# Attention and mixture of experts in one block, with the handover, the routing table and the combination rewritten

**Profiler page.** The page is one execution under the profiler, slowest core; times in us unless marked ns, Lnnn a source line. Parts: engine busy times, 40 slices in busy tenths (PEclk is TensorE's granted clock), DMA queues, the critical chain, the costliest instruction groups (busy, mean ns, idle before and its releaser), DMA issues.

```text
span 690.9 us, 13079 instructions
## 1 busy us (share of the span) xinstructions
PE 643.7 (93%) x3644; PEld 521.9 (76%) x3644; DVE 573.7 (83%) x933; ACT 395.8 (57%) x568; POOL 346.7 (50%) x434
## 2 busy tenths in 40 slices
PE   3799999999999997999999999999999999999890
PEld 2466656666566624999999999999999999999880
DVE  5378899999999885887889989989899899895773
ACT  4577788878788773112265565565665665654100
POOL 5367878877787640064223534633435424212544
PEclk9999999999999999999999999999999999999995
DMA  6463444343443610302979999999999999963767
GB/s 205 130 199 108 130 129 131 115 141 116 145 129 117 221 64 28 127 1 65 253 226 308 290 305 285 288 305 294 285 298 297 297 294 288 296 207 104 248 210 273
DMA packets 90846, 137.34 MB, mean 199 GB/s; under 512 B 11096, under 2 KB 51032, under 8 KB 90816
## 3 DMA queue, kind: packets, MB, share of 16 engines
q1 hardware_dynamic: 83456, 112.84, 53.1%
q0 software_dynamic: 7360, 24.12, 10.5%
HBM read 99.70 MB, written 20.97 MB: 175 GB/s over the span
## 4 chain that ended last, share of the span: by engine, by line
PE 54%; DVE 4%; DMA 1%; issue 1%; POOL 0%; ACT 0%; POOLq 0%; DVEq 0%; ACTq 0%
PE ps_h L1404 12%; PE ps_h L1405 12%; PE ps_h L1406 12%; PE ps_y L1421 6%; PE ps_y L1422 6%; PE ps_y L1423 6%; DMA xt<-ys 1%; DVE x L1324 1%; PE ps_y L1431 1%; DVE x_lo L1147 1%; DVE g_f L1160 0%; DVE g_hi L1165 0%; DVE top_i L1198 0%; DVE xt L50 0%; DVE g_lo L1167 0%
## 5 line engine op out<-in xcount | busy, mean ns | idle before, releaser
L1404 PE MATMUL ps_h<-x_hi,w_hi 128*128 128x256 f32 x744 | 210.6, 283 | 2.0 <-DVE x_lo L1147 2.0
L1405 PE MATMUL ps_h<-x_lo,w_hi 128*128 128x256 f32 x744 | 210.1, 282 | 0.0
L1406 PE MATMUL ps_h<-x_hi,w_lo 128*128 128x256 f32 x744 | 209.2, 281 | 0.0
L1404 PEld LDWEIGHTS ps_h<-x_hi,w_hi 128*128 128x128 f32 x744 | 134.4, 181 | 3.8 <-DVE x_lo L1147 2.2
L1405 PEld LDWEIGHTS ps_h<-x_lo,w_hi 128*128 128x128 f32 x744 | 134.2, 180 | 1.2
L1406 PEld LDWEIGHTS ps_h<-x_hi,w_lo 128*128 128x128 f32 x744 | 134.9, 181 | 0.0
L683 PE MATMUL ps_o<-probs,v_t 128*128 128x512 f32 x256 | 120.1, 593 | 0.0
L1013 POOL DMA_INDIRECT ys<-y_sb,slots_out x46 | 50.5, 1099 | 88.2 <-ACT y_sb L1089 74.2
L524 DVE TENSOR_REDUCE qmax<-ps_max 128x2 fp32r<-128x1024 f32 x64 | 78.3, 1224 | 17.1 <-PE ps_max L639 14.8
L86 DVE TENSOR_TENSOR w_lo<-w_f,w_hi 128x1408 fp32r<-128x1408 f32 x50 | 79.0, 1617 | 1.1 <-ACT w_hi L75 0.3
L1078 ACT ACTIVATE silu<-ps_h 128x256 f32<-128x256 f32 (+1 forms) x93 | 33.7, 371 | 78.7 <-PE ps_h L1406 77.7
(11 more groups left out here) (148 smaller groups left out, 1182.3 us busy)
## 6 DMA issues: line engine op xcount, KB each, us to landing
w_f<-in_L_ffn_w_dram SPq DMA_DIRECT2D x46, 704.0 KB, 4.3
w_f<-in_L_ffn_w_dram SPq DMA_DIRECT2D x23, 512.0 KB, 4.8
xt<-x_rows SPq DMA_DIRECT2D x184, 64.0 KB
xd<-in_x_dram SPq DMA_DIRECT2D x64, 128.0 KB, 2.6
kd<-in_ctx_dram SPq DMA_DIRECT2D x64, 128.0 KB, 2.6
xt<-ys SPq DMA_DIRECT2D x12, 512.0 KB, 5.7
w_f<-in_L_ffn_w_dram SPq DMA_DIRECT2D x23, 192.0 KB, 5.9
k_rows<-in_ctx_dram SPq DMA_DIRECT2D x64, 64.0 KB, 2.0
```

The costliest lines, as they stand in the source:

```text
L1404: nc.tensor.matmul(acc, hi[:, c, cols], x_hi[b][:, c, :], start=c == 0, stop=False)
L1405: nc.tensor.matmul(acc, hi[:, c, cols], x_lo[b][:, c, :], start=False, stop=False)
L1406: last = nc.tensor.matmul(acc, lo[:, c, cols], x_hi[b][:, c, :], start=False, stop=c == KC - 1)
```

**Old kernel.**

| what | value |
|---|---|
| median of 3 runs | 692.52 us (691.81 to 692.8) |
| the profiled execution's own time | 692.92 us |
| its span in the trace | 690.9 us |
| TensorE matmul busy | 643.7 us (93%) |
| TensorE weight load busy | 521.9 us (76%) |
| VectorE busy | 573.7 us (83%) |
| ScalarE busy | 395.8 us (57%) |
| GpSimd busy | 346.7 us (50%) |

**Computes.**

```python
def reference(x, ctx, lengths, gate_w, w1, w2, w3, sw1, sw2, sw3):
    q = layernorm(x)                                   # (4, 512, 512): 8 heads of 64 channels
    s = SCALE * log(lengths)[:, None, None, None]
    p = softmax(s * einsum('bhdq,bhdk->bhqk', heads(q), heads(ctx)), axis=-1)
    x = x + einsum('bhqk,bhdk->bhdq', p, heads(ctx)).reshape(x.shape)
    t = layernorm(x).reshape(2048, 512)
    top, idx = top_k(sigmoid(t @ gate_w.T), 2)         # gate_w (8, 512)
    top = 2.5 * top / (sum(top, -1, keepdims=True) + 1e-20)
    combine = sum(one_hot(idx, 8) * top[..., None], axis=1)
    y = einsum('eth,ehd->etd', silu(t @ w1[e]) * (t @ w3[e]), w2)   # hidden size 352
    routed = einsum('etd,te->td', y, combine)
    shared = silu(t @ sw1) * (t @ sw3) @ sw2
    return x + (routed + shared).reshape(x.shape)
```

**Patch.**

1. Both stages are in one block, and each engine goes on from attention to experts without a common stop. The last pieces of attention are put into the experts' streams. The last two normalised tiles are turned by TensorE (`turn_tile`), no longer by transfers; their additions to x1 are on VectorE. The shared weights are loaded and split in iterations 2 and 3.
2. The logits are made as four matmuls that each write a different group of 32 output partitions (`ps_l`); a matmul with `gate_sum` adds the four and turns them. Scores are made in two parts: 12 tiles, then 4. `g_hi` of the early groups is on ScalarE.
3. The table holds the row number alone, in 4 pieces rather than 8, and its entries are made on VectorE. Weights are applied in the combination at the end, by two multiply-adds on VectorE for each tile; GpSimd adds nothing there. The combination has 12 buffers rather than 6.
4. The shared expert has 4 groups ahead of the routed ones and 4 behind. The first routed group's gathered rows are turned by TensorE (`turn_rows`).

```diff
@@ attention, end
-        step(NT - 1, 0, 1, NT // 2 - 1)
-        weights_low(0)
-        step(NT - 1, 1, 1, NT // 2 - 1)
-        turn_sums(NT - 1, 1)
-        normalize(NT - 1)
-        weights_low(1)
-        tile_turn(NT - 3, 1)
-        tile_stats(NT - 1)
-        tile_turn(NT - 2, 0)
-        dve.wait_ge(whi_made, 4)
-        weights_low(2)
-        tile_turn(NT - 1, 1)
...
@@ experts, VectorE
         def combine(tiles):
 
             for t in tiles:
-                dve.wait_ge(S["both_summed"], t + 1)
+                dve.wait_ge(both_landed[t % NZ], 16 * (t // NZ + 1))
                 if 2 * NA <= t < NT - 2:
                     dve.wait_ge(S["y_taken"], 2 * NX + t + 1)
-                nc.vector.tensor_tensor(x1[:, t, :], x1[:, t, :], both[t % NZ][:, 0, :],
-                                        ALU.add).then_inc(S["combined"], 1)
+                nc.vector.scalar_tensor_tensor(x1[:, t, :], both[t % NZ][:, 0, :], weight_f[:, 0, t:t + 1], x1[:, t, :],
+                                               ALU.mult, ALU.add).then_inc(S["plane_added"], 1)
+                dve.wait_ge(S["plane_added"], t + 1)
+                nc.vector.scalar_tensor_tensor(x1[:, t, :], both[t % NZ][:, 1, :], weight_f[:, 1, t:t + 1], x1[:, t, :],
+                                               ALU.mult, ALU.add).then_inc(S["combined"], 1)
...
             if at(s, NA + NX, 0):
-                combine((2, 3))
+                combine(range(0, 5))
             if at(s, NA + NX, 1):
-                combine((7, 8, 9))
-
+                combine(range(5, 10))
+            if at(s, NA + NX, 2):
+                combine(range(10, NT))
+
+        head = keep["dve"]
+        head["add_last"](NT - 2)
+        split_x(-NA, -NA % 2)
+        head["tile_turn"](NT - 4, 0)
+        head["turn_sums"](NT - 1, 0)
+        head["tile_stats"](NT - 2)
+        head["turn_sums"](NT - 1, 1)
+        head["normalize"](NT - 1)
+        head["add_last"](NT - 1)
+        head["tile_stats"](NT - 1)
         nc.vector.memset(ones_b[:, :], 1.0).then_inc(S["consts_set"], 1)
-        for s in range(-NA, 2 - NA):
-            split_x(s, s % 2)
-        scores()
-        slot_weights()
+        head["tile_turn"](NT - 3, 1)
+        dve.wait_ge(first["q_low"], NH)
+        split_x(1 - NA, (1 - NA) % 2)
+        scores(0)
+        scores(1)
+        choose()
         for m in range(MH):
-            hidden(0, m)
-        places()
+            hidden_product(0, m)
+            hidden_low(0, m)
         steps(dve, step)
...
@@ experts, TensorE
-        late = T // L - dims["early_logits"]
-        for n, q in enumerate(range(dims["early_logits"], T // L)):
+        def logits(q):
+
+            pe.wait_ge(first["xt"], min((q + 1) * (L // P), NT - 2))
+            if q == 3:
+                pe.wait_ge(S["xt_last"], 2)
+            if q >= 2:
+                pe.wait_ge(S["logits_made"], q - 1)
             for c in range(KC):
-                last = nc.tensor.matmul(ps_y[n % 2][0:E, :], gate_t[:, c, :], xt[:, c, bass.ts(q, L)], start=c == 0,
-                                        stop=c == KC - 1)
+                last = nc.tensor.matmul(ps_l[c * 32:(c + 1) * 32, q % 2, :], gate_t[:, c, :], xt[:, c, bass.ts(q, L)],
+                                        start=True, stop=True)
             last.then_inc(S["logits_ready"], 1)
...
+        def turn_tile(n, b):
+
+            pe.wait_ge(first["x_hat"], NT - 1 + n)
+            for c in range(KC):
+                last = nc.tensor.transpose(ps_y[n][:, bass.ts(c, P)], x_hat[b][:, c:L:KC], ident[:, :])
+            last.then_inc(S["tile_turned"], 1)
+
+        def turn_rows():
+
+            pe.wait_ge(x_landed[0], 32)
+            for j in range(2):
+                for c in range(KC):
+                    last = nc.tensor.transpose(ps_l[:, j, bass.ts(c, P)], x_rows[:, j, c:L:KC], ident[:, :])
+                last.then_inc(S["rows_turned"], 1)
...
-        up(-NA, -NA % 2, [0, 1])
-        count_ranks()
+        pe.wait_ge(first["row"], NH)
+        logits(0)
+        logits(1)
+        up(-NA, -NA % 2, [0])
+        pe.wait_ge(first["numer"], NH)
+        pe.wait_ge(first["sums"], NH)
+        turn_tile(0, 2)
+        logits(2)
+        turn_tile(1, 0)
+        turn_logits(0)
+        logits(3)
+        up(-NA, -NA % 2, [1])
+        turn_logits(1)
         up(-NA, -NA % 2, [2])
...
@@ build
-    dims = {"B": B, "C": C, "L": L, "T": T, "E": E, "H": H, "routed_scale": 2.5, "early_logits": 3,
-            "shared_first": 5}
+    dims = {"B": B, "C": C, "L": L, "T": T, "E": E, "H": H, "routed_scale": 2.5,
+            "shared_first": 4}
...
-        for stage in (attention_block, experts_block):
+        block = common.enter_context(nc.Block("layer"))
+        for name, stage in (("attention", attention_block), ("experts", experts_block)):
             with ExitStack() as ctx:
-                stage(nc, ctx, dims, dram, keep)
+                stage(nc, ctx, block, sem_of(name), dims, dram, keep)
```

More of the change, by code:

```diff
@@ L155, in attention_block @@
     x1_landed = sem("x1_landed")
-    x_landed = [sem(f"x_landed{p}") for p in range(2)]
+    x_landed = [sem(f"head_x_landed{p}") for p in range(2)]
     k_landed = [sem(f"k_landed{p}") for p in range(2)]
@@ L274, in _ @@
         load(3, 1)
+        for n, w in enumerate((dram["sw1"], dram["sw3"], dram["sw2"])):
+            load_part(sp, weights, n, w, w_landed[n])
         for i in range(4, 6):
@@ L282, in _ @@
                 store(k * 2 + b, b, b)
[L284 to L288, removed]
+        for t in range(NT - 4, NT - 2):
+            store(t, t % 2, t % 2)
+        for t, b in ((NT - 2, 2), (NT - 1, 0)):
+            sp.wait_ge(xhat_made, t + 1)
+            sp.dma_start(xn_rows[bass.ts(t, P), :], x_hat[b][:, :]).then_inc(last_stored, 16)
         sp.wait_ge(pad_stored, 32)
@@ L464, in _ @@
         step(NT - 2, 1, 0)
-        weights_high(0)
         step(NT - 1, 0, 1)
[L467 to L483, removed]
+        keep["act"] = {"numerators": numerators, "tile_norm": tile_norm, "tile_copy": tile_copy}
     @block.vector
@@ L488, in _ @@
         nc.vector.memset(ones_f[:, :], 1.0)
+        nc.vector.memset(gate_t[:, :, :], 0.0)
         for b in range(2):
@@ L558, in tile_turn @@
         def tile_turn(t, b):
[L559 to L562, removed]
+            dve.wait_ge(blocks_landed, 64 * (t + 1))
             if not isinstance(t, int) or t >= 1:
@@ L600, in step, with weights_low @@
                 values(i + 1, 1 - b, turns + b)
+        def weights_low(part):
+            dve.wait_ge(whi_made, part + 1 + part // 2)
+            split_low(nc, weights, part, 0, wlo_made, nc.vector)
         for i in range(4):
             step(i, 0, i % 2, i // 2)
+            if i == 3:
+                weights_low(1)
             step(i, 1, i % 2, i // 2)
+            if i >= 2:
+                weights_low(2 * i - 4)
         with dve.Fori(0, (NT - 6) // 2) as k:
@@ L728, in _, with experts_block @@
             step(i, 1, i % 2, i // 2)
[L730 to L736, removed]
-                                        stop=c == KC - 1)
-            last.then_inc(logits_ready, 1)
-def experts_block(nc, ctx, dims, dram, keep):
+    keep["heads"] = NH
+    keep["done"] = {"row": row_made, "k_low": klo_made, "q_low": qlo_made, "weighed": pv_done, "numer": numer_made,
+                    "sums": sums_turned, "x_hat": xhat_made, "xt": xt_made, "xn": xhat_stored, "xn_last": last_stored, "pad": pad_stored,
+                    "high": whi_made, "low": wlo_made}
+    keep["x_hat"] = x_hat
+def experts_block(nc, ctx, block, sem, dims, dram, keep):
     T, L, E, H = dims["T"], dims["L"], dims["E"], dims["H"]
@@ L761, in ps @@
         return ctx.enter_context(nc.psum_tensor(name, shape, dt))
-    def sem(name):
-        return ctx.enter_context(nc.semaphore(name))
     x1, xt, ident, ones_f = keep["x1"], keep["xt"], keep["ident"], keep["ones_f"]
[L767 to L773, removed]
+    gate_t, gate_sum, logits_t = keep["gate_t"], keep["gate_sum"], keep["logits_t"]
+    x_rows, weights, x_hat = keep["x_rows"], keep["weights"], keep["x_hat"]
+    NH, first = keep["heads"], keep["done"]
     x_hi = [sb(f"x_hi{b}", [P, KC, GROUP], F32R) for b in range(2)]
@@ L843, in experts_block @@
-    place_at = [y_sb[j // 2][j % 2][:, 0:CH * 2 * NX].rearrange("p (k g) -> p k g", g=2 * NX) for j in range(4)]
-    NB = len(row_at)
+    dst_table = sb("dst_table", [P, 2 * NX], U32)
+    y_sb = [[sb(f"y_sb{p}{j}", [P, L]) for j in range(2)] for p in range(2)]
+    for half in ("hi", "lo"):
+        weights[half].append([sb(f"w{n}_{half}1", [P, c, f], F32R)
+                              for n, c, f in ((1, KC, H), (3, KC, H), (2, MH, L))])
+    w_hi, w_lo = weights["hi"], weights["lo"]
+    both = [xt[:, c, 0:2 * L].rearrange("p (j l) -> p j l", j=2) for c in range(4)]
@@ new lines, in experts_block @@
+    both += [x_rows[:, 2 * c:2 * c + 2, :] for c in range(2)]
+    both += [pair_of(f[:, :, :]) for f in weights["f"]]
```

(115 more changed lines are left out.)

316 lines of the change are left out of this document (168 added, 148 removed).

**After the run.** The kernel now needs 1.7% less time.

The changed kernel took 680.07 us (median of 4 runs, 679.04 to 681.75) where the kernel before took 692.16 us beside it: a ratio of 0.983, 95% interval 0.9805 to 0.9855, so 12.1 us less. Sampled once more later it took 681.26 us against 692.9 us, a ratio of 0.9854 (0.9813 to 0.9896). The profiled execution of the changed kernel took 679.04 us, with a span of 677.3 us.

The account below looks back on a forecast made before the run. TensorE was taken to bound both stages, busy 337.87 of 340 us among the groups, so time could come only from its two idle places: 692.5 - 10 (handover) - 5.5 (tail) = 677.0 us, range 669 to 684.

Parts of the forecast that it names:

- the handover: Between attention and the first up product: a gain of 14.5 us, less losses, of which 10 us remain.
- the tail: After the last hidden part: 17 us of combination, additions and store where it took 20, a gain put at 3 to 6 us.
- Attention is not slowed by more than 1 us: In attention: the weight splits moved early into it cost 1 us.
- The second third of the first up product starts at 258.5 to 259 us: At the handover: it starts there rather than at 273.4, a gain of 14.5 us.
- The turn by TensorE in place of transfers: At the handover: the last normalised tile needs a TensorE turn and a copy, 1.5 us, rather than a trip through transfers.
- The small losses in the middle: Taken off the handover's gain: 1 us hidden-product wait, 1.5 us eight transposes of gathered rows, 1 us table and slot weights.
- The strongest way to the other side: First routed group: table, gather and weights come late, TensorE waits 12.7 us and again in the tail, about 694 us; slower 0.04.

**Why the prediction was right, and where its terms were off.**

The forecast was 677.0 us in a range of 669 to 684, by 10 us at the handover between the stages and 5.5 us at the tail. Measured: 680.07 us. The direction and the two places were right, and the handover was the larger. The sizes were not, and that the total came within 3.1 us is in part luck. The 10 us were a gain of 14.5 at the handover less 4.5 of losses in attention and in the groups behind it. In the profiles the handover gave 10.1 us, attention gave 3.0 back and the 400 us of groups between cost 0.7: 6.4 us net, not 10. The tail gave 7.2 us, not 5.5. The forecast was a gain of 2.2%, the measured one is 1.7% with an interval of 1.45 to 1.95%. If "faster" means 2% or more, the chance of 0.94 was too high.

**The main cause.** TensorE, busy over 99% of the time within the groups, was idle or on side work at both ends of them, and both ends got shorter.

At the handover (24.6 us before, 14.4 after) most of the gain is less work for TensorE, and the smaller part is less idleness, which the forecast had as the source. Its busy time fell from 19.5 to 12.6 us and its idle time from 5.1 to 1.8. The logits took 15.5 us in one column group and take 4.9 in four, against 2.6 us more for turning them and 1.4 for turning two tiles. With the logits in one column group again the kernel took 683.61 us, and its handover was 4.0 to 4.6 us longer. With a third of the first group's up product no longer run while the last tile is normalised, the kernel took 685.19 us against 681.26 beside it, its handover 4.3 to 4.9 us longer. The two do not add up to the 10.1 us, and no run has the common stop between the stages put back, at which TensorE had idled 4.4 us.

At the tail (16.7 us before, 9.6 after) one shared group was moved behind the routed ones, so that VectorE can combine five more tiles before the last hidden parts: with five groups ahead again, and all else changed, the kernel took 688.9 us rather than 680.07, and its end after the last matmul went from 9.6 us back to 16.7. Eleven tiles' combination on VectorE (16.0 us) then filled it, where six took 8.8; before the change it was read-backs and GpSimd.

**Attention is not slowed by more than 1 us: this step failed.** The forecast priced the weight splits put into attention's early iterations at 1 us. Attention ended 3.0 us later, and up to 6.6 us in variants that share it. With the splits put back to the end of the stage it ended at 248.89 us, as before the change, but the kernel took the same 680.03 us, as the first group then waited 6.1 us for them. So that the splits cost this is shown. Through which engine is in part argued. The step gave no reason for its 1 us and overlooked GpSimd, which makes each head's inputs: under the splits its operations took 1.91, 2.53 and 2.27 us rather than 0.76, 1.28 and 0.76, 3.9 us of the 4.3 by which these heads fell back. But the splits also filled VectorE and ScalarE there, for which TensorE waited as well, and no run takes the engines apart. The Trainium skill, "SBUF — State Buffer", section "SBUF: two separate sides", says that a VectorE operation with two SBUF inputs and a GpSimd operation that reads SBUF exclude one another for the length of the instruction. The trace agrees: each split subtracts two tiles of SBUF, and the three stretched operations lost 1.15, 1.25 and 1.51 us where they lay under a split for 1.26, 1.41 and 1.70.

**The second third of the first up product starts at 258.5 to 259 us: it started at 266.39.** This term (14.5 us) was too large: the start moved by 7.1 us. Three us are attention's late end. The last tile was normalised 7.9 us after attention's last matmul (259.87), where I had 6.5, an estimate without a row behind it. The rest is TensorE's own work between that tile and the up product, for which I had a turn, a copy and the last logits, and nothing for the other tiles: the first 12 tiles' logits were turned in 3.71 us, as matmuls with a stationary tile of 128 rows for each tile and not of 8, and from 262.7 to 269.5 us the granted clock was at 0.5, 1.2 GHz, after TensorE had been idle 1.57 us. The kernel before had a stretch at 0.5 there as well (263.3 to 266.7). Up matmuls started 0.21 us apart at 1.2 GHz and 0.12 us at 2.4.

**The turn by TensorE in place of transfers: worth less than the sum had it.** It was taken as what frees the last tile. With transfers put back the kernel took 681.62 us, the same within the intervals, since the transfers ran under the turn of the other tiles' logits; the handover was 1.2 to 1.9 us longer.

**The small losses in the middle, 1 us for the hidden product and 2.5 for gathered rows, table and slot weights: 0.7 us net.** TensorE waited 0.4 us for the hidden product and 0.9 us for its low parts in all. The eight transposes of gathered rows took 0.98 us, and no wait for the gather came with them. Against that, TensorE's waits in this stretch fell from 3.0 us (2.0 of them a single wait for the low part of the rows) to 1.3, which the forecast did not have.

**The tail, 3 to 6 us, 5.5 in the sum: 7.2 us.** The terms written down (8.4 for the combination, 1.4 for two additions, 7 for the store: 17 of 20 us) give 3 us, and the 5.5 in the sum is not worked out from them. The combination was sized rightly (it took 8.8). The store was not. The 7.1 us behind the addition that began at 683.08 us were 1.3 us of the last two additions, which the sum so counts twice, 2.2 us of store, and 3.6 us until GpSimd's closing instruction was over, 9.1 us long and begun at 681.6 us. That GpSimd adds nothing at the end took this wait away: the closing instruction ran from 620.5 us on, and the span ended 2.6 us after the last addition rather than 5.8. No run has GpSimd's additions back alone; in the variant with five shared groups ahead, where GpSimd adds nothing either, it was 2.6 us too.

**The strongest way to the other side**, table, gather and weights too late for the first routed group with one shared group less, did not come: none of TensorE's 1.3 us of waits in the groups was for the table or a gather, and it was busy 299.85 of 300 us from 320 us on.

The total came out near since the errors partly cancelled in the profiles: attention and handover were forecast too well (by 2.0 and 4.4 us), middle and tail too badly (by 2.8 and 1.7 us).

**What to carry to other kernels.**

When work is taken off the end of one stage and slipped into a loop that looks to have room, look at the engines beside the one that gets it, and price it by the loop's period: here the early splits bought nothing (680.07 against 680.03 us). At a tail, count what stands on the last engine behind the last dependency: the group that lets five tiles of combination go in front of it shortened the tail by 7.2 us, and without it 12 buffers left the tail at 16.7 us. Look too at which engine closes last: GpSimd's last addition at 683.05 us held the end of the span 3.6 us past the last store. In a gap of the bounding engine, independent work can be worth more than its own length, where the clock falls later by it: 2.9 us of matmuls shortened the handover by 4.3 to 4.9 us here. And before a gain is put down to idleness, split the stretch into busy and idle time: at the handover 6.8 of the 10.1 us were TensorE's own work.

**What the runs showed of the hardware that was not expected.**

- Four column groups ran 16 logit matmuls in 1.92 us where one group took 7.03 us, 3.7 times as long, both at full clock. The Trainium skill, "TensorE: Matmul & The Clock Gate", section "Part 3: Packing small matmuls — row/col tiling", has 2.38 times for three column tiles; the four here did better in proportion. The price is a turn of 3.71 us (part of it at 1.2 GHz) rather than 0.91 us.
- With the logits in one group TensorE was never idle at the handover, and the granted clock stayed at 1.00 there; in the changed kernel, with 1.57 and 0.22 us of idleness, it was at 0.5 for 6.8 us. The kernel with the steady clock was still the slower one.
- The instruction that closes GpSimd's stream took 9.09 us in the kernel before and 9.13 us in the changed one. It costs time only where GpSimd works to the end: the span ended 3.6 us behind the last store before, and 0.4 us in the changed kernel.
- The same program's attention stage ended at 251.95 and at 253.12 us in two profiles. Against the kernel before, head 7 was 1.42 us ahead in one and 0.60 in the other, and both then fell back under the splits, by 4.3 and 4.6 us to head 11. In the variant with five groups first the fall was 7.0 us, and there the granted clock between 60 and 90 us was 0.94, where it was 1.00 in the changed kernel. In all four variants whose attention ended at 254.5 us or later the clock fell to 0.5 at about 80 us (79.4 to 80.8), in two of them again at 93 us; in the two profiles of the changed kernel, and in the two kernels without early splits, it was not.
